# Stacked queries and keys of batch 0 made by selecting products on TensorE, and later splits

**Profiler page.** The page is one execution under the profiler, slowest core; times in us unless marked ns, Lnnn a source line. Parts: engine busy times, 40 slices in busy tenths (PEclk is TensorE's granted clock), DMA queues, the critical chain, the costliest instruction groups (busy, mean ns, idle before and its releaser), DMA issues.

```text
span 681.9 us, 9804 instructions
## 1 busy us (share of the span) xinstructions
PE 562.4 (82%) x3287; PEld 331.9 (49%) x3287; DVE 427.9 (63%) x1057; ACT 299.5 (44%) x620; POOL 176.1 (26%) x193
## 2 busy tenths in 40 slices
PE   3628989888998699999999999986662489999980
PEld 2302444444443144444444444455552389999980
DVE  4939688887358877777346576575776134444443
ACT  1602665565667555554352552434420144434430
POOL 2375000010013660004720000011177513333330
PEclk9955899999999799999999999998985699999995
DMA  7598960000049300000000000060011389999957
GB/s 239 166 185 187 187 96 2 2 3 2 1 167 306 118 1 0 1 0 0 0 1 0 0 1 0 0 138 1 1 40 48 96 282 312 322 317 305 324 196 192
DMA packets 53433, 72.32 MB, mean 106 GB/s; under 512 B 11436, under 2 KB 41460, under 8 KB 52964
## 3 DMA queue, kind: packets, MB, share of 16 engines
q1 hardware_dynamic: 50392, 66.75, 34.7%
q0 software_dynamic: 2272, 4.69, 2.0%
q10 hardware_dynamic: 720, 0.27, 0.2%
HBM read 59.53 MB, written 22.08 MB: 120 GB/s over the span
## 4 chain that ended last, share of the span: by engine, by line
PE 39%; DMA 8%; DVE 7%; SPq 5%; issue 3%; POOL 3%; ACT 2%; POOLq 0%; ACTq 0%; DVEq 0%
PE psum L1568 20%; DMA sorted_y<-yb,xb 3%; DMA wb<-in_wall_dram 3%; PE psum L1565 3%; PE psum L1497 3%; PE psum L1499 3%; POOL sorted_x L667 2%; PE psum L1745 2%; PE psum L1566 1%; DVE hidden L1068 1%; PE psum L1618 1%; SPq L507 1%; PE psum L1592 1%; SPq L520 1%; PE psum L1675 1%
## 5 line engine op out<-in xcount | busy, mean ns | idle before, releaser
L1568 PE MATMUL psum<-hidden,ew 128*128 128x512 f32 x320 | 143.8, 592 | 0.0
L1568 PEld LDWEIGHTS psum<-hidden,ew 128*128 128x128 f32 x320 | 60.7, 190 | 71.9 <-issue 70.8
L716 ACT ACTIVATE probs<-psum 128x512 f32<-128x512 f32 x128 | 72.6, 596 | 52.0 <-PE psum L1393 51.5
L933 DVE TENSOR_REDUCE negmax<-psum 128x4 f32<-128x1024 f32 x64 | 76.3, 1217 | 29.0 <-PE psum L1370 28.8
L1328 DVE SCALAR_TENSOR_TENSOR gated<-psum,wb,silu_g 128x128 f32<-128x128 f32 x156 | 43.9, 345 | 71.2 <-ACT silu_g L869 58.6
L1745 PE MATMUL psum<-xbT,wb 128*128 128x128 f32 x624 | 78.6, 280 | 3.4 <-DMA wb<-in_wall_dram 3.4
L1745 PEld LDWEIGHTS psum<-xbT,wb 128*128 128x128 f32 x624 | 74.4, 195 | 5.0 <-DMA wb<-in_wall_dram 5.0
L869 ACT ACTIVATE silu_g<-psum,wb 128x128 f32<-128x128 f32 x156 | 44.5, 368 | 61.6 <-PE psum L1745 61.5
L681 POOL DMA_INDIRECT sorted_y<-yb,xb x39 | 37.3, 957 | 89.2 <-DVE yb L1320 89.2
L554 POOL TENSOR_SCALAR rstd<-meanvar 128x4 f32<-128x4 f32 x16 | 4.1, 257 | 195.0 <-DVE meanvar L883 195.0
L1393 PE MATMUL psum<-qs,ks 50*128 50x256 bf16 x256 | 47.3, 284 | 7.0 <-ACT probs L716 5.1
(11 more groups left out here) (229 smaller groups left out, 941.8 us busy)
## 6 DMA issues: line engine op xcount, KB each, us to landing
wb<-in_wall_dram SPq DMA_DIRECT2D x39, 516.0 KB, 4.2
wb<-in_wall_dram SPq DMA_DIRECT2D x39, 256.0 KB, 4.4
sorted_x<-in_slots_dram SPq DMA_DIRECT2D x1, 9815.0 KB, 33.0
stacked<-parts SPq DMA_DIRECT2D x8, 384.0 KB, 5.2
qs<-stacked SPq DMA_DIRECT2D x8, 384.0 KB, 7.7
ks<-stacked SPq DMA_DIRECT2D x8, 384.0 KB, 8.5
xb<-sorted_x SPq DMA_DIRECT2D x39, 65.0 KB, 3.3
ctxT<-in_ctxT_dram SPq DMA_DIRECT2D x2, 1024.0 KB, 6.6
```

Of the source, the lines that this page charges most:

```text
L716: nc.scalar.activation(probs[:, g % 2, h % 4, :, :], s2[n % 2].rearrange("p (k q) -> p k q", k=2), ACT.Exp, scale=float(HD) ** -0.5).then_ ...
L933: nc.vector.tensor_reduce(negmax[:, p].rearrange("p h q -> p (h q)"), psum[:, i:i + 2, :].rearrange("p h (q k) -> p (h q) k", q=2), AX.X, ...
L1568: last = nc.tensor.matmul(dst, ew2[:, j, cols], hidden[:, k - 1, j, c, :], start=False, stop=(j == 3))
```

**Starting point.**

| | us |
|---|---|
| median of 3 runs | 683.96 (683.12 to 692.32) |
| profiled execution | 683.74 |
| its span | 681.9 |
| TensorE busy | 562.4 (82%) |
| VectorE busy | 427.9 (63%) |
| ScalarE busy | 299.5 (44%) |

**Task.**

```python
x = x + tanh(g_xattn[0]) * xattn(layernorm(x), ctx, ctx, Wq, bq, Wk, bk, Wv, bv, Wo, bo)

def xattn(query, key, value, ...):
    Q = split_heads(query @ Wq.T + bq)      # (8, 16, 256, 8)
    K = split_heads(key @ Wk.T + bk)
    V = split_heads(value @ Wv.T + bv)
    scores = einsum('bhqd,bhkd->bhqk', Q, K) / sqrt(8)
    attn = softmax(scores, axis=-1)
    return merge_heads(einsum('bhqk,bhkd->bhqd', attn, V)) @ Wo.T + bo
```

**Modification.**

`stack_pair` makes the stacks of batch 0 from `parts` with 0/1 constants (`stack_sel`), three products each for queries and keys, in banks 4 and 5, and ScalarE copies them to `qs` and `ks`. Chunk 0 goes through device memory for batch 1's columns alone. The rows of ones are loaded behind these copies. The first chunk of `ctxT`, the identity and the rest have semaphores of their own; `stack_sel` counts among the constants and is issued behind x. VectorE splits chunks 0 and 1 as before, and chunks 2 and 3 within batches 0 and 1; `qk` has three buffers. The clearing of `route` moves behind the last projection of the attention.

```diff
+            sp.dma_start(ident[:], a["ident"]).then_inc(ident_in, 16)
+            sp.dma_start(ctxT[:, 0:CH], a["ctxT"][:, 0:CH]).then_inc(ctx_in, 16)
+            for dst, src in ((wkT, a["wkT"]), (wvT, a["wvT"]), (wqT, a["wqT"])):
                 sp.dma_start(dst[:], src).then_inc(consts_in, 16)
-            sp.dma_start(ctxT[:], a["ctxT"]).then_inc(ctx_in, 16)
-            for c in range(1, NC):
+            sp.dma_start(x[:, TC:2 * TC, :], xv[:, TC:2 * TC, :]).then_inc(x_in[1], 16)
+            sp.dma_start(ctxT[:, CH:T], a["ctxT"][:, CH:T]).then_inc(ctx_rest_in, 16)
+            for c in range(2, NC):
                 sp.dma_start(x[:, c * TC:(c + 1) * TC, :], xv[:, c * TC:(c + 1) * TC, :]).then_inc(x_in[c], 16)
+            sp.dma_start(stack_sel[:].bitcast(U16), a["stack_sel"]).then_inc(consts_in, 16)
...
             stack_out(0)
             stack_in(0)
             stack_out(1)
+            key_rows_of_ones()
+            place_maxima(0, 0)
             stack_in(1)
-            place_maxima(0, 0)
             place_maxima(0, 1)
...
+            for p in range(PAIRS):
+                act.wait_ge(stack_psum, p + 1)
+                nc.scalar.copy(stacks[0:64 + ROWS, :, p, 0:S], bank[4 + p % 2][0:64 + ROWS, :].rearrange("p (s n) -> p s n", s=2)).then_inc(first_stacks, 1)
...
+            keep_values(0)
+            split(0, 0)
+            split(0, 1)
+            keep_values(1)
+            split(1, 0)
+            keep_values(2)
+            split(1, 1)
+            keep_values(L)
...
                     maxima_of(PAIRS * b + LEAD + p)
+                    if b < 2 and p in (1, 4):
+                        split(2 + b, p // 4)
...
-            pe.wait_ge(consts_in, 16 * N_CONSTS)
+            pe.wait_ge(ident_in, 16)
...
                 if c == 0:
                     pe.wait_ge(ctx_in, 16)
+                    pe.wait_ge(consts_in, 16 * N_CONSTS)
+                if c == 1:
+                    pe.wait_ge(ctx_rest_in, 16)
...
+            def stack_pair(p):
+                rows = slice(32 * (p // 2), 32 * (p // 2) + 32)
+                if p >= 2:
+                    pe.wait_ge(first_stacks, p - 1)
+                for s in range(2):
+                    for i in range(3):
+                        last = nc.tensor.matmul(bank[4 + p % 2][:, s * S:(s + 1) * S], stack_sel[rows, p % 2, s, i, :], parts[rows, 0, s, i, 0:S],
+                                                start=(i == 0), stop=(i == 2))
+                last.then_inc(stack_psum, 1)
...
-            pe.wait_ge(stacks_in[0], 64)
             pe.wait_ge(parts_ready, 1)
+            stack_pair(0)
+            stack_pair(1)
             for n in range(LEAD):
                 keep_busy(o[n % 2][:, S:2 * S], 2, True)
+                if n < PAIRS:
+                    pe.wait_ge(first_stacks, n + 1)
+                if n == PAIRS:
+                    pe.wait_ge(stacks_in[0], 64)
                 scores_by_query(n // PAIRS, n % PAIRS)
+                if n + 2 < PAIRS:
+                    stack_pair(n + 2)
+                if n in (5, 9):
+                    pe.wait_ge(first_stacks, PAIRS - 1 + n // 8)
                 if n in (5, 9):
                     transpose_maxima(0, n // 8)
```

More of the change, by code:

```diff
@@ L135, in flamingo @@
         bo = sa("bo", [P, D])
-        qk = sa("qk", [P, 2, CH])
+        qk = sa("qk", [P, L, 2, CH])
         rest = sa("rest", [P, 2, CH])
         parts = sa("parts", [P, NC, 2, 3, CH], BF16)
-        qs = sa("qs", [P, PAIRS, T], BF16)
-        ks = sa("ks", [P, PAIRS, T], BF16)
+        stacks = sa("stacks", [P, 2, PAIRS, T], BF16)
+        qs, ks = stacks[:, 0], stacks[:, 1]
+        stack_sel = sa("stack_sel", [P, 2, 2, 3, P], BF16)
         v_all = xT[:].rearrange("p (t h d) -> p t h d", h=H, d=HD)
@@ L180, in flamingo @@
         shares1 = sm("shares1", [P, NT, 2])
-        router_h = w1t[:, 0, :]
+        router_h = w2t[:, 0, :]
         route = w1t[:, 1:3, :].rearrange("p a n -> p (a n)").bitcast(BF16).rearrange("p (t n) -> p t n", n=P)
@@ L265, in flamingo @@
         ctx_in = sem("ctx_in")
+        ident_in = sem("ident_in")
+        ctx_rest_in = sem("ctx_rest_in")
+        stack_psum = sem("stack_psum")
+        first_stacks = sem("first_stacks")
         stats_ready = sem("stats_ready")
@@ L426, in _ @@
             sp.dma_start(x[:, 0:TC, :], xv[:, 0:TC, :]).then_inc(x_in[0], 16)
-            for dst, src in ((ident, a["ident"]), (wqT, a["wqT"]), (wkT, a["wkT"]), (wvT, a["wvT"])):
+            sp.dma_start(ident[:], a["ident"]).then_inc(ident_in, 16)
+            sp.dma_start(ctxT[:, 0:CH], a["ctxT"][:, 0:CH]).then_inc(ctx_in, 16)
+            for dst, src in ((wkT, a["wkT"]), (wvT, a["wvT"]), (wqT, a["wqT"])):
                 sp.dma_start(dst[:], src).then_inc(consts_in, 16)
-            sp.dma_start(ctxT[:], a["ctxT"]).then_inc(ctx_in, 16)
-            for c in range(1, NC):
+            sp.dma_start(x[:, TC:2 * TC, :], xv[:, TC:2 * TC, :]).then_inc(x_in[1], 16)
+            sp.dma_start(ctxT[:, CH:T], a["ctxT"][:, CH:T]).then_inc(ctx_rest_in, 16)
+            for c in range(2, NC):
                 sp.dma_start(x[:, c * TC:(c + 1) * TC, :], xv[:, c * TC:(c + 1) * TC, :]).then_inc(x_in[c], 16)
+            sp.dma_start(stack_sel[:].bitcast(U16), a["stack_sel"]).then_inc(consts_in, 16)
             for dst, src in ((rw1, "rw1"), (rw2, "rw2"), (rb1, "rb1"), (ew1, "ew1"), (eb1, "eb1"), (ew2, "ew2"), (eb2, "eb2"),
@@ L441, in _, with key_rows_of_ones, stacked_columns @@
             sp.dma_start(weight_sel[:].bitcast(U16), a["weight_sel"]).then_inc(weights_in, 16)
-            for h in range(2):
-                sp.dma_start(ks[64 * h + ROWS:64 * h + ROWS + 2, :, :].bitcast(U16), a["key_ones"].rearrange("r (p n) -> r p n", p=PAIRS)).then_inc(key_ones, 16)
+            def key_rows_of_ones():
+                sp.wait_ge(first_stacks, PAIRS)
+                for h in range(2):
+                    sp.dma_start(ks[64 * h + ROWS:64 * h + ROWS + 2, :, :].bitcast(U16), a["key_ones"].rearrange("r (p n) -> r p n", p=PAIRS)).then_inc(key_ones, 16)
+            def stacked_columns(c):
+                return slice(c * CH + (0 if c else S), (c + 1) * CH)
             def stack_out(c):
                 sp.wait_ge(parts_ready, c + 1)
-                pc = parts[:, c]
+                pc = parts[:, c, :, :, 0 if c else S:CH]
+                cols = stacked_columns(c)
                 for s, r0, r1, lo in ((0, 0, 3, 0), (0, 3, 4, 2), (0, 4, 6, 1)):
-                    sp.dma_start(stacked[s, :, r0:r1, chunk(c)], pc[:, s, lo:lo + r1 - r0, :]).then_inc(stacked_out[c], 16)
+                    sp.dma_start(stacked[s, :, r0:r1, cols], pc[:, s, lo:lo + r1 - r0, :]).then_inc(stacked_out[c], 16)
                 for r0, r1, part in ((0, 3, 2), (3, 5, 1), (5, 6, 0)):
-                    sp.dma_start(stacked[1, :, r0:r1, chunk(c)],
-                                 pc[:, 1, part:part + 1, :].to_broadcast([P, r1 - r0, CH])).then_inc(stacked_out[c], 16)
+                    sp.dma_start(stacked[1, :, r0:r1, cols],
+                                 pc[:, 1, part:part + 1, :].to_broadcast([P, r1 - r0, CH if c else S])).then_inc(stacked_out[c], 16)
             def stack_in(c):
                 sp.wait_ge(stacked_out[c], 96)
+                cols = stacked_columns(c)
                 for h in range(2):
@@ L460, in stack_in @@
                     view = stacked.rearrange("s (p a d) r n -> s a (d r) p n", a=2, d=HD)
-                    sp.dma_start(qs[rows, :, chunk(c)], view[0, h, :, :, chunk(c)]).then_inc(stacks_in[c], 16)
-                    sp.dma_start(ks[rows, :, chunk(c)], view[1, h, :, :, chunk(c)]).then_inc(stacks_in[c], 16)
+                    sp.dma_start(qs[rows, :, cols], view[0, h, :, :, cols]).then_inc(stacks_in[c], 16)
+                    sp.dma_start(ks[rows, :, cols], view[1, h, :, :, cols]).then_inc(stacks_in[c], 16)
             def place_maxima(b, half):
@@ L575, in add_output_bias @@
                 pool.wait_ge(bo_gated, 1)
-                pool.wait_ge(parts_ready, NC)
+                pool.wait_ge(parts_ready, 2)
                 for c in range(NC):
@@ L584, in scale_weights @@
                 pool.wait_ge(weights_in, 16 * N_WEIGHTS)
-                nc.gpsimd.memset(route, 0.0).then_inc(route_zero, 1)
                 steps.then(nc.gpsimd.memset(euler[:, 0:4], math.e))
@@ L627, in _ @@
             rstd_of_chunk(1, NC - 2)
+            pool.wait_ge(y_psum, B)
+            nc.gpsimd.memset(route, 0.0).then_inc(route_zero, 1)
             rstd_of_chunk(1, NC - 1)
@@ L688, in _ @@
                 act.dma_start(dst[:], src).then_inc(consts_in, 16)
-            act.wait_ge(consts_in, 16 * N_CONSTS)
-            nc.scalar.activation(tg[:], gates[:], ACT.Tanh).then_inc(tg_ready, 1)
             for c in range(NC):
@@ L693, in _ @@
                 nc.scalar.copy(xT[:, chunk(c)], bank[4 * (c % 2)][:]).then_inc(xT_ready, 1)
+                if c == 0:
+                    act.wait_ge(consts_in, 16 * N_CONSTS)
```

(37 more changed lines are left out.)

**Effect.** Slower: a run takes 3.1% more time than it did.

The changed kernel takes 708.77 us (703.74 to 719.5, 10 runs) against 686.88 us (683.12 to 692.84, 10 runs) before: ratio 1.0307, 95% interval 1.025 to 1.0365. The profiled execution has a span of 703.8 us against 681.9. The ratios leave out executions that took over 1.5% longer than the fastest of their kernel, so a ratio need not be the quotient of two medians.

A forecast was written before the change was run, and what follows sets the result against it. TensorE's waits and clock were taken to set the time, the clock being the larger term. From 683.96: 6 off (start), 5 on (stacking), 1 off (maxima), 3.5 off (clock), 2 on (splits) gave 680.5 us, between 672 and 687.

The forecast's parts named there:

- the price of the late splits: Batches 0 and 1: four splits of about 1.8 us move to VectorE, busy 15.25 of 18 us; about 2 us on.
- The term for the maxima: TensorE's wait on the maxima gets shorter: 1 us off.
- The head and the stacking: Kernel start up to key scores: scores start near 41 instead of 47.3, key scores between 58 and 64, now 63.20.
- 6 us off for the earlier start: Scores start near 41 instead of 47.3, as TensorE's wait for batch 0's stacks falls away: 6 us off.
- 5 us on for the stacking: Between the scores, six further pairs are stacked on TensorE, six products each: 5 us on.
- A stacked pair: Between the scores, each pair's six products cost TensorE up to 1.8 us at the half clock.
- The first context product: Head of the kernel: starts at 11.45 before; waits about 4 us for selector constants issued behind all of x.
- ScalarE's last read of a projection: End of the head: delayed, but rid of the wait for a single high buffer, it ends near 37.
- The clock: After the stacking, full clock comes earlier, not surely; about 4 us saved by a stage without half clock, 3.5 counted.
- The strongest way to the other side: Half clock all through the stacking, key scores at 64 or later, VectorE delays batch 1: ends at 687 us.

**Why the prediction was wrong.**

**The main cause.** The kernel became 3.07% slower (ratio 1.0307) because the stores of chunks 2 and 3 to device memory stand in SyncE's in-order stream ahead of the transfers that place the next batches' maxima, and the change makes those stores wait for splits that VectorE now does inside batches 0 and 1. The first half of batch 1's maxima was ready at 63.1 us and issued at 77.5; before, it was ready at 65.3 and issued at 65.9. TensorE waited 15.5 us for placed maxima, where it had waited for none. Three runs show it. With the late splits alone added to the kernel before, the ratio was 1.0323 and the waits were 15.4 us. With the changed kernel's splits put back early and the stream left as it is, the ratio was 1.0064 and the waits were 2.4 us. With the changed kernel's stores of chunks 2 and 3, and the reads that need them, merely moved behind the placings in that stream, late splits kept, the ratio was 1.0035 (0.9989 to 1.0081) and the waits were 4.5 us. The difference of the ratios, 1.0307 - 1.0035 = 0.0272, is 18.7 us of 686.88.

**The step that failed: the price of the late splits.** The prediction took them as VectorE time alone, four of 1.8 us against a slack, "about 2 us". As VectorE time that was well sized: with the stores out of the way TensorE waits 2.4 us once for VectorE behind a split. It left out who waits for the result, and in place of 2 us the late splits alone, on the kernel before, cost 21.6 (710.37 against 688.74). The split of chunk 2 ends at 73.6 us, and its first reader is a store in a stream whose next entries are urgent, while the stacks that the store is for are first used by the scores of batch 4, which run within batch 2. Over the stretch from the first key score to the residual of batch 2, with the same 536 products, TensorE was idle for 12.8 us more than before and busy for 10.5 us more.

**The term for the maxima: wrong sign.** The prediction took 1 us off for a shorter wait on the placed maxima. The first key scores did come without a longer wait (1.67 us, as before). But the read of chunk 1's stacks now goes out at 56.2 us, directly ahead of the second half of batch 0's maxima at 58.2, which cost 1.97 us, and batches 1 and 2 then cost 13.5 more. The Trainium skill, "DMA: Bandwidth & Descriptors", section "Queues, rings and completion order", says that on each DMA engine descriptors are consumed in ring order, though a later one may finish its write before an earlier one. The trace fits this: the 2 KB transfers issued from 58.19 on, behind four reads of 384 KB, let TensorE go only at 69.92. Whether their place behind the reads or the shared DMA engines set that time was not separated.

**The head and the stacking: the net right, both terms too small.** The prediction expected the scores near 41 us and the key scores between 58 and 64; they came at 37.8 and 60.97. Its 6 us off for the earlier start measured 9.5, and its 5 us on for the stacking measured 7.3, so that 1 us of net gain was forecast and 2.2 came; that the two errors nearly cancel is luck. A stacked pair was put at up to 1.8 us at the half clock and took 1.45. The first context product was expected 4 us later, behind the selector constants, and came 2.9 us later; ScalarE's last read of a projection, expected to end near 37 us, ended at 34.6.

**The clock: 3.5 us off forecast, 10.5 on measured.** The prediction hoped for an earlier full clock. The granted clock did rise earlier, to 1.00 in 68 to 70 us, where before it stayed at half until about 74; but in those 2 us TensorE was busy for 0.08, waiting for maxima, and in 72 to 74 the clock was 0.50 again. Then TensorE stood idle 4.92 us until 81.65, and the granted clock was 0.50 from 82 to 100, with TensorE busy 16.86 of 18 us; before it was 1.00 there, busy 16.81, with 186 products recorded against 110. The Trainium skill, "TensorE: Matmul & The Clock Gate", section "HAM oscillation — how this bites in real kernels", describes a wait for a transfer that throttles the array, so that the work behind it starts cold; by that rule the half clock belongs to the waits, and the trace agrees in that the clock was at half behind the two longest of them. How long it stayed there differs: from 82 to about 102 us behind the 4.92 us wait, but only from 118 to about 126 behind the 5.94 us one. In the kernel before with the late splits alone, it was back at 1.00 in 90 to 94 behind a wait of 4.62 us that ended at 82.91. No run held the clock alone, and what sets this length stays open.

**The terms together.** 9.5 us off for the start, 7.3 on for the stacking, 12.8 on for idle time and 10.5 on for slower products make 21.1 us, the delay of batch 2's residual.

**The strongest way to the other side** was named as a half clock through the stacking, with VectorE delaying batch 1, 687 us. The half clock through the stacking came (0.50 from 36 to 62), and the time was still kept there. Batch 1 was delayed, by the ordering of transfers, which the prediction did not follow, and not by VectorE's load.

**What stays open.** With the splits ahead of the maxima again, the rest of the change has a ratio of 1.0064 (1.0018 to 1.011); with the stores and reads last, 1.0035. Why a head that gains 2.2 us brings no gain at the end is known in part. With the splits put back early the first key score starts at 64.37 us, later than the 63.20 of the kernel before, so the gain is gone there. With the stores and reads last it starts at 62.14, but the 536 products take 65.9 us against 58.0: 5.3 us more idle time, and 2.6 us more of busy time at a granted clock of 0.87 against 0.90. Five of the ten times of that kernel are 698 us or more, and what those executions lost was not traced. A fuller reordering, which sends the read of chunk 1's stacks behind one more set of placings, measured 1.0116: it cured the waits on maxima and made one of 4.66 us for that read.

**What to carry to other kernels.**

When work is postponed because its engine has slack, find its first consumer and read on in that consumer's stream: a store that waits in an in-order stream delays every urgent small transfer behind it, whatever its own deadline. Put the waits in a stream in the order in which they are fulfilled, with the transfers that the critical engine needs ahead of bulk stores and reads. Such waits on TensorE can cost more than themselves, since a half clock may follow: here 12.8 us of added idle time went with 10.5 us of slower products.

**What the hardware showed that was not expected.**

A fully busy TensorE can stay at the half clock for long. In the changed kernel the first of these two windows shows it (54 to 58 us, busy 4.00 of 4 at 0.50) and the second shows a less busy TensorE at nearly the full clock (74 to 78 us, busy 2.47 of 4 at 0.92):

```profile
54.00:58.00 4.00, 4.00 (x25) 1.02 (x24) 3.93 (x6) 0.36 (x1) 0.00 (x0) 0.50 0.16 30
```

```profile
74.00:78.00 4.00, 2.47 (x34) 1.24 (x32) 3.58 (x3) 2.90 (x6) 0.00 (x0) 0.92 0.88 293
```

From 36 to 58 us TensorE was busy throughout at 0.50. Of these rows the busier have the lower clock, so a forecast from such rows of when the clock returns should be given as a range.
